# A graph network on one core: one-hots of six tiles in one comparison, and the edge weights multiplied onto the gathered rows

## The chip, the core and the metric

The kernel runs on one core of one Trainium2 chip. The time is the device time of the whole program in microseconds (us), the median of several runs. The engines are named as in the profile: PE is TensorE's matmuls (PEld its weight loads), DVE is VectorE, ACT is ScalarE, POOL is GpSimd, SP is SyncE, which here only issues DMAs.

## The reference

Four graph layers run over 6,250 nodes with 64 features and 206,250 edges that are sorted by destination (`dst`). The change lies in the first layer:

```
pa  = sigmoid(edge_attr @ ps_w.T)          # one weight per edge
msg = pa * (x * cj)[src]                   # the row of the source node, scaled
h   = segment_sum(msg, dst, 6250) * ci     # summed at the destination
x   = layernorm(x + h)
```

The three layers behind it (a two-step SAGE convolution, a sum over both directions of the edges, and a sum followed by two linear maps) need the same sums over edges. The kernel writes them as products with count matrices, which it builds while it does the first layer.

## The kernel before, in words

The nodes are cut into 50 blocks of 125. A *turn* handles two blocks, an even and an odd one, and there are 25 turns (`TURNS`). After the turns come five passes that multiply features by the stored count matrices; neither the diff nor the prediction touches them.

In a turn each engine runs a list of 25 steps, `for g in range(GR)` in its `build_turn`. The engines are tied by semaphores only, so one engine can be some steps ahead of another.

- DVE builds one-hots. For every second step it compares keys with a ramp: `KOH` and `LOH` (`one_hot`, L655), and from step 10 on also `KWH`, which is `KOH` times weights (`weighted`, L665). Between these it places other work: at step 3 and step 20 the products of edge features for a later turn (`dot_of`, L619 and L622), at steps 4, 6, 8, 10 and 13 the weighted one-hots `OHW` of the even block's edges (`weights_of_edges`, L681; the table `OHAT` sets the steps), at step 15 the keys of the next turn (`make_keys`, L599 to L609), at steps 16 and 17, 21 and 23 the layer norm of the turn before.
- PE multiplies the one-hots into counts (`windows`, L1574 and L1577), turns finished count blocks (L1587), sums the odd block of the turn before (`odd_rows`, L1597), and at steps 12, 14, 16, 18 and 20 sums the even block: `G` (gathered rows) times `OHW`, six tiles of 128 edges each time (`even_rows`, L1619; table `OUTAT`).
- POOL gathers. In `prepare` it first fetches the keys of the next turn (`slots_of`: `KS`, then `PW`), then 30 tiles of source rows into `G` in five groups of six (`rows_of`). All of these are indirect DMAs (L975). Group r may start only when PE has used group r of the present turn (`ow_used`).
- ACT copies sums out of PSUM, SP moves the large tiles to and from memory.

`G`, `OHW` and the keys `KS` and `PW` have one buffer each. So three engines follow each other in a ring: PE's first `even_rows` of a turn frees `G`; POOL then gathers 30 tiles and, behind them on its own queue, `KS` and `PW`; DVE's `make_keys` at step 15 of the next turn waits for these two; what DVE builds after step 15 is what PE waits for late in the turn; and from there PE works its way to the `even_rows` of the turn after.

The weights `pac` come from DVE's products and ACT's sigmoid of the turn before, `dlc` is the destination of each edge less the first node of the block. `iota_f` is the ramp 0 to 127 in f32.

Of the kernel before, what the change touches and what calls it, by code (L numbers as in the profile page):

```python
# [12 lines left out]
ALU = mybir.AluOpType  # L13
# [3 lines left out]
P = 128  # L17
N, E, D = 6250, 206250, 64
# [36 lines left out]
TURNS = NB // 2  # L55
OG = 5
GR = BN // OG
# [3 lines left out]
FD = 2 * FT  # L61
DT = BN - FT
K2 = 2 * NB
LG = 6
LR = -(-GT // LG)
# [3 lines left out]
TRO = {0: 0, 2: 1, 4: 2, 6: 3, 8: 4, 9: 5, 10: 6}  # L69
TRE = {13: 0, 15: 1, 17: 2, 19: 3, 21: 4, 22: 5, 23: 6}  # L70
OHAT = {4: 0, 6: 1, 8: 2, 10: 3, 13: 4}
OUTAT = {12: 0, 14: 1, 16: 2, 18: 3, 20: 4}
ODDAT = {g: (6 * (g - 2) - max(0, g - 7), 6 * (g - 1) - max(0, g - 6)) for g in range(2, 11)}

# [50 lines left out]
def build(nc, x_t, cj_t, ci_t, src, dst, samples, edge_attr, ps_w, w1, b1, w2, b2, w3, w3o, b3s, b3i, b3o,  # L125
# [16 lines left out]
    with ExitStack() as ctx:  # L142
        def sb(name, shape, dt, c=ctx):
            return c.enter_context(nc.sbuf_tensor(name, shape, dt))

        def sem(name):
            return ctx.enter_context(nc.semaphore(name))
# [3 lines left out]
        iota_f = sb("iota_f", [P, P], F32)  # L151
# [47 lines left out]
        with ExitStack() as lay0:  # L199
            OHW = sb("OHW", [P, LR * LG, BN], F32, lay0)  # L200
# [9 lines left out]
        dlc = sb("dlc", [P, GT], F32)  # L210
        pac = sb("pac", [P, BT], F32)
# [38 lines left out]
        with ExitStack() as lay0:  # L250
# [5 lines left out]
            G = sb("G", [P, GT, D], F32, lay0)  # L256
# [64 lines left out]
        key_made, key_tr, keys_out, kpf_used = sem("key_made"), sem("key_tr"), sem("keys_out"), sem("kpf_used")  # L321
# [11 lines left out]
        tr_out = sem("tr_out")  # L333
        ow_ready = sem("ow_ready")
        ow_used = sem("ow_used")
        at_stored = [sem("at_stored0"), sem("at_stored1")]
        a_stored = [sem("a_stored0"), sem("a_stored1")]
        a_free = a_stored[1]
        rows_in = [sem(f"rows_in{r}") for r in range(LR)]
# [20 lines left out]
        def cnt_after(g):  # L360

            return g + 1 + (1 if g >= MID else 0)
# [5 lines left out]
        def tiles_of(r):  # L368

            return min(LG, GT - r * LG)  # L370
# [22 lines left out]
        def need(e, s, v):  # L393

            if not isinstance(v, int) or v > 0:
                e.wait_ge(s, v)
# [4 lines left out]
        def _(e):  # L401
            st = Count(dve_step)

            def step(ins, wait=True):
                v = st(ins)
                if wait:
                    e.wait_ge(dve_step, v)
                return v
# [102 lines left out]
            dotr = Count(dot_ready)  # L511
# [64 lines left out]
            ohr, owr = Count(oh_ready), Count(ow_ready)  # L576
            mvr, x3r = Count(mv_ready), Count(x3_ready)
            evr, odr = Count(even_taken), Count(odd_taken)
            kpr = Count(kpf_used)

            def at(t, j):
                return t[:, bass.ds(j, 1), :].rearrange("p a d -> p (a d)")
# [1 line left out]
            def loop(trips, body, counts, grow):  # L584

                with e.Fori(0, trips) as i:
                    for c, n in zip(counts, grow):
                        c.enter(i, n)
                    body(i)
                    for c in counts:  # L590
                        c.leave(trips)
# [56 lines left out]
            def one_hot(to, g, n, col, width):  # L648


                full = [P, n, width // 2, 2]
                s0 = slot_of(g)
                twos = iota_key[:, 0:width].rearrange("p (c s) -> p c s", s=2).unsqueeze(1).to_broadcast(full)
                want = kl[:, col * BN + OG * g:col * BN + OG * g + n, :].unsqueeze(2).to_broadcast(full)
                return e.tensor_tensor(to[:, s0:s0 + n, :].rearrange("p t (c s) -> p t c s", s=2), twos, want, ALU.is_equal)  # L655
# [20 lines left out]
            def weights_of_edges(i, r):  # L676

                need(e, ow_used, LR * (i - 1) + r + 1)
                for q in range(tiles_of(r)):
                    t = r * LG + q  # L680
                    ins = e.tensor_scalar(OHW[:, t, 0:FD], iota_f[:, 0:FD], dlc[:, t:t + 1], pac[:, t:t + 1], ALU.is_equal, ALU.mult)  # L681
                owr(ins)

            def build_turn(i, first=False, last=False):

                e.wait_ge(keys_out, i + 1)
                need(e, oh_ready, GR * i)
                flat = KPF[:, 0:2 * BN].unsqueeze(2).to_broadcast([P, 2 * BN, 2])
                step(e.tensor_copy(kl[:, :, :], flat))
                for g in range(GR):  # L690
                    if g % 2 == 0:
                        m = min(2, GR - g)
                        need(e, win_ready, GR * i + (g - 4 if 6 <= g < GR - 1 else min(g - 5, 0)))
                        v = step(one_hot(KOH, g, m * OG, 0, K2), False)
                        ins = one_hot(LOH, g, m * OG, 1, P)
                        if g + m > SPLIT:
                            e.wait_ge(dve_step, v)
                            ins = weighted(g, m * OG)
                        ohr(ins, m)
                    if g == 1:  # L700
                        e.wait_ge(dst_in, 16 * (i + 1))
                        step(e.tensor_scalar(dlc[:, :], dstc[:, :], base[:, bass.ds(2 * i, 1)], None, ALU.subtract))  # L702
                        e.sem_inc(dlc_made, 1)
                    if g == 3 and not last:
                        dot_of(1, i + 1)
                    if g == 8:
                        planes()
                    if g in OHAT:
                        if OHAT[g] == 0:
                            e.wait_ge(sig_ready, 2 * i + 2)  # L710
                        weights_of_edges(i, OHAT[g])
                    if g == 15 and not last:
                        make_keys(i + 1)
                    if g in (16, 17) and not first:
                        rows_stats(i - 1, g - 16)
                    if g == 20 and not last:
                        dot_of(0, i + 1)
                    if g in (21, 23) and not first:
                        rows_done(i - 1, (g - 21) // 2)

            make_keys(0)
            build_turn(0, first=True)
            loop(TURNS - 2, lambda i: build_turn(i + 1), (st, mvr, x3r, evr, odr, dotr, ohr, owr, kpr),
                 (1 + (GR + 1) // 2 + 1 + 2 * 2 + 2 * 1 + 2 * 3 + 1 + 11, 2, 2, 1, 1, 2, GR, LR, 1))
            build_turn(TURNS - 1, last=True)
            for b in range(2):
                rows_stats(TURNS - 1, b)
# [794 lines left out]
        def _(e):  # L1522

            e.wait_ge(dve_step, V["masks"])
            for g in range(TCOLS):
                for c in range(SCOLS):
                    ins = e.matmul(PS[:, 0, g:g + 1], masks[c][:, g * P:(g + 1) * P], ones_b[:, :], start=c == 0, stop=c == SCOLS - 1)
# [5 lines left out]
            for c in range(2):  # L1533
                ins = e.transpose(PS[:, 7, P + c * D:P + (c + 1) * D], W4a[:, c, :], ident_f[0:D, 0:D])
# [4 lines left out]
            for c in range(2):  # L1539
                ins = e.matmul(PS[:, 7, 3 * P:3 * P + D], b4w[:, c, :], W4b[:, c, :], start=c == 0, stop=c == 1)  # L1540
# [6 lines left out]
            for k, frm in enumerate((starts_at, late_at, firsts, gaps[:, 1, 0:BN], gaps[:, 0, 0:BN], gaps[:, 0, BN:2 * BN])):  # L1547
                rows = DT if k == 1 else BN
                ins = e.transpose(PS[0:rows, 0, k * TURNS:(k + 1) * TURNS], frm, ident_f[0:TURNS, 0:TURNS])
# [61 lines left out]
            def even_rows(i, r):  # L1611

                if r == 0:
                    need(e, even_flat, i)
                e.wait_ge(rows_in[r], 16 * tiles_of(r) * (i + 1))
                e.wait_ge(ow_ready, LR * i + r + 1)
                for q in range(tiles_of(r)):
                    t = r * LG + q
                    ins = e.matmul(PS[0:D, 6, 0:FD], G[:, t, :], OHW[:, t, 0:FD], start=t == 0, stop=t == GT - 1)  # L1619
                ins.then_inc(ow_used, 1)  # L1620

            def build_turn(i, first=False, last=False):

                for g in range(GR):
                    windows(i, g)
                    if g in TRO and not first:
                        if g == 0:
                            e.wait_ge(cnt_out, CNT * i)
                        turn_blocks(i - 1, 1, TRO[g])
                    if g in ODDAT and not first:  # L1630
                        if g == 2:
                            e.wait_ge(keys_out, i + 1)
                        odd_rows(i - 1, *ODDAT[g])
                    if g in OUTAT:
                        even_rows(i, OUTAT[g])
                    if g in TRE:
                        if g == MID + 1:
                            e.wait_ge(cnt_out, CNT * i + cnt_after(MID) - 1)
                        turn_blocks(i, 0, TRE[g])
                    if g == SPLIT + 1 and not first:  # L1640
                        turn_rows(i - 1)
                    if g == 18 and not last:
                        need(e, even_taken, i)
                        need(e, odd_taken, i)
                        turn_keys(i + 1)
# [158 lines left out]
```

## Time and profile before

| | us |
|---|---|
| median of three runs (2227.6 to 2230.0) | 2228.83 |
| the profiled execution's own time | 2213.99 |
| its span, first to last instruction | 2212.3 |
| DVE busy, whole span | 1664.1 (75%) |
| PE busy, whole span | 1889.0 (85%) |
| POOL busy, whole span | 982.8 (44%) |
| OHW one-hots on DVE (L681), 750 instructions | 201.9 |

The profile cuts the span into 40 slices of 55.3 us. In slices 5 to 25, where the turns are, DVE stands at 9 tenths or more, while it stands at 3 to 7 later. The turns start at the rows `CAST kl<-KPF` (L689), one in each turn; a line of the trace gives the start, the duration, the engine, the line of the kernel, the operation and what it writes and reads, and in brackets the idle time ahead of it with what ended that. A row "x6" merges six instructions: its duration runs from the start of the first to the end of the last, and on DVE a next instruction can start some 0.08 us before the one ahead has ended.

### The profile page before, as it was taken

What the parts mean: (1) busy time and instruction counts of PE and PEld (TensorE: products, weight loads), DVE (VectorE), ACT (ScalarE), POOL (GpSimd) and SP (SyncE); (2) the same over time, 40 slices, a digit from 0 to 9 for tenths busy, and PEclk for the clock granted to TensorE, in tenths of its full rate; (3) what the DMA queues carried; (4) which work ended last, traced back from release to release, by engine and by line L of the source; (5) the groups of instructions that cost most, each with busy time, mean ns of one, the idle gap of its engine ahead of it and who ended that gap; (6) DMA issues with size and microseconds to landing.
All of it is one profiled execution on the core that took longest, in us unless ns stands there. A gap on an engine that the chain in (4) does not pass through costs nothing.

```text
span 2212.3 us, 54852 instructions
## 1 busy us (share of the span) xinstructions
PE 1889.0 (85%) x17515; PEld 1415.3 (64%) x17515; DVE 1664.1 (75%) x3718; ACT 1201.2 (54%) x2727; POOL 982.8 (44%) x846
## 2 busy tenths in 40 slices
PE   1027888888888888888888888889999999999998
PEld 1027777777777777777777777745555555555555
DVE  5768999999999999999999999455566744443332
ACT  0017777777777777777777777656665500111111
POOL 3537667777777777777777777000000000000001
PEclk9999888888888888888888899999999999999999
DMA  3434443444444444444444444277676698888985
GB/s 116 92 87 125 121 121 121 126 136 134 139 122 122 134 132 140 132 122 121 122 140 127 144 124 123 77 298 276 262 276 254 259 313 276 289 272 243 298 283 141
DMA packets 232165, 383.94 MB, mean 174 GB/s; under 512 B 61306, under 2 KB 170385, under 8 KB 228653
## 3 DMA queue, kind: packets, MB, share of 16 engines
q1 hardware_dynamic: 202858, 352.37, 46.8%
q0 software_dynamic: 29248, 30.84, 7.5%
q8 instruction: 30, 0.49, 0.1%
q14 instruction: 29, 0.24, 0.0%
HBM read 296.55 MB, written 86.48 MB: 173 GB/s over the span
## 4 chain that ended last, share of the span: by engine, by line
DVE 41%; PE 35%; issue 15%; ACT 3%; POOL 2%; DMA 2%; DVEq 1%; SPq 0%; ACTq 0%; POOLq 0%
PE PS L1714 27%; DVE KWH L665 8%; DVE OHW L681 7%; DVE LOH L655 5%; DVE KOH L655 5%; DVE ea L619 5%; PE PS L1697 2%; PE PS L1597 2%; POOL G L975 2%; ACT spare L1476 2%; PE PS L1689 1%; PE PS L1574 1%; DMA wst_dram<-below 1%; PE PS L1587 1%; POOL EW L975 1%
## 5 line engine op out<-in xcount | busy, mean ns | idle before, releaser
L975 POOL DMA_INDIRECT G<-y_dram,srcc x750 | 850.7, 1134 | 326.0 <-issue 215.1
L1714 PE MATMUL PS<-ring,XB 125*128 125x500 fp8e4 (+1 forms) x3250 | 693.6, 368 | 2.3 <-issue 2.3
L1357 ACT ACTIVATE pairs<-PS 128x500 fp8e4<-128x500 f32 (+1 forms) x650 | 397.7, 623 | 307.9 <-PE PS L1574 209.6
L1574 PE MATMUL PS<-KOH,LOH 128*128 128x100 f16 x3125 | 415.9, 226 | 148.6 <-DVE KWH L665 108.1
L1714 PEld LDWEIGHTS PS<-ring,XB 125*128 125x128 f16 x3250 | 318.4, 99 | 316.0 <-issue 4.5
L1574 PEld LDWEIGHTS PS<-KOH,LOH 128*128 128x128 f16 x3125 | 267.6, 107 | 226.7 <-issue 157.5
L1063 POOL DMA_DIRECT2D out<-OUTS x12 | 15.9, 1323 | 805.3 <-DVE OUTS L892 749.9
L1597 PE MATMUL PS<-W,Y 125*64 125x140 f32 x2500 | 371.2, 301 | 0.0
L1386 ACT ACTIVATE pairs<-PS 125x1024 fp8e4<-125x1024 f32 (+1 forms) x350 | 326.6, 933 | 20.2 <-PE PS L1587 20.1
L1597 PEld LDWEIGHTS PS<-W,Y 125*64 125x64 f32 x2500 | 312.0, 145 | 24.2 <-issue 4.1
L1577 PE MATMUL PS<-KWH,LOH 128*128 128x100 f16 x3500 | 312.2, 223 | 0.0
L1577 PEld LDWEIGHTS PS<-KWH,LOH 128*128 128x128 f16 x3500 | 267.4, 106 | 0.0
L655 DVE TENSOR_TENSOR LOH<-iota_key,kl 128x1280 f16<-128x1280 f16 (+1 forms) x325 | 257.4, 792 | 0.0
L1587 PE MATMUL PS<-ident_b,pairs 128*128 128x128 bf16 x2500 | 227.8, 240 | 26.8 <-ACT pairs L1386 25.6
L665 DVE TENSOR_TENSOR KWH<-KOH,ph 128x1000 f16<-128x1000 f16 (+1 forms) x400 | 227.1, 608 | 0.0
L655 DVE TENSOR_TENSOR KOH<-iota_key,kl 128x1000 f16<-128x1000 f16 (+1 forms) x325 | 212.6, 654 | 15.8 <-DVE dlc L702 5.1
L1375 ACT ACTIVATE W<-PS 128x500 f32<-128x500 f32 x350 | 210.3, 601 | 0.0
L681 DVE TENSOR_SCALAR OHW<-iota_f,dlc,pac 128x110 f32<-128x110 f32 x750 | 201.9, 361 | 3.0
L1587 PEld LDWEIGHTS PS<-ident_b,pairs 128*128 128x128 fp8e4 x2500 | 173.8, 108 | 37.4 <-issue 37.3
L1619 PE MATMUL PS<-OHW,G 128*64 128x110 f32 x1500 | 170.8, 264 | 0.0
L1454 ACT ACTIVATE AGT<-PS 128x500 f32<-128x500 f32 (+1 forms) x65 | 37.1, 571 | 242.9 <-PE PS L1714 239.3
L1476 ACT ACTIVATE spare<-ring 125x500 fp8e4<-125x500 fp8e4 (+1 forms) x260 | 152.6, 590 | 0.8 <-issue 0.8
(218 smaller groups left out, 1726.2 us busy)
## 6 DMA issues: line engine op xcount, KB each, us to landing
ring<-at_dram SPq DMA_DIRECT2D x240, 640.0 KB, 5.3
at_dram<-pairs SPq DMA_DIRECT2D x50, 800.0 KB
a_dram<-pairs SPq DMA_DIRECT2D x50, 768.0 KB
ring<-a_dram SPq DMA_DIRECT2D x60, 640.0 KB, 5.1
ea<-edge_attr SPq DMA_DIRECT2D x26, 1216.0 KB
ea<-edge_attr SPq DMA_DIRECT2D x26, 960.0 KB
G<-y_dram,srcc POOLq DMA_INDIRECT x750
ring<-at_dram SPq DMA_DIRECT2D x20, 320.0 KB, 3.4
```

What stands on the lines that cost most here:

```text
L655: return e.tensor_tensor(to[:, s0:s0 + n, :].rearrange("p t (c s) -> p t c s", s=2), twos, want, ALU.is_equal)
L665: ins = e.tensor_tensor(KWH[:, c, s0:s0 + t1 - t0, :].rearrange("p t (c s) -> p t c s", s=2), hot, w, ALU.mult)
L681: ins = e.tensor_scalar(OHW[:, t, 0:FD], iota_f[:, 0:FD], dlc[:, t:t + 1], pac[:, t:t + 1], ALU.is_equal, ALU.mult)
L975: e.indirect_dma_start(out=to, out_offset=None, in_=table, in_offset=bass.IndirectOffsetOnAxis(ap=index, axis=axis)).then_inc(s, 16)
L1357: e.activation(to, frm, ACT.Copy, scale=CSC, saturate=False).then_inc(cnt_out, 1)
L1375: e.activation(W[:, :, q0 + lo - FD:q0 + n - FD], frm, ACT.Copy, scale=1.0 / PSC).then_inc(w_out, 1)
L1386: e.activation(slot, frm, ACT.Copy, saturate=False, accum_out=degc[:, b, n:n + 1]).then_inc(tr_out, 1)
L1574: ins = e.matmul(PS[:, g % 2, at], LOH[:, t, :], KOH[:, t, :], start=True, stop=True)
L1577: ins = e.matmul(PS[:, 2 + g % 2, at], LOH[:, t, :], KWH[:, c, t, :], start=c == 0, stop=c == 1)
L1587: ins = e.matmul(banks[:, k, :], slots[:, b, h * PITCH:(h + 1) * PITCH], ident_b[:, :], start=True, stop=True)
L1597: ins = e.matmul(PS[0:D, 7, 320:320 + 2 * DT], Y[:, h, :], W[0:BN, h, :], start=h == 0, stop=h == NB - 1)
L1714: ins = e.matmul(sums, XB[:, PLANE[p], h, 0:P], moving, start=h == 0, stop=h == NB - 1)
```

## The change

Before, each of the 30 tiles of a turn had one `tensor_scalar` on 110 columns that compared the ramp with the tile's destinations and multiplied by the edge weight in one instruction. Now one `tensor_tensor` compares six tiles at once and yields plain ones and zeros, with no weight in them. The weights are multiplied instead onto the gathered rows `G`, in place, by a second `tensor_tensor` for each six tiles (`rows_times`). It has a table of its own, `SCAT`, at steps 6, 8, 10, 13 and 16, and it waits for the gather to land. PE's `even_rows` waits for that product (`rows_scaled`) in place of the gather. The wait for the sigmoid moves with the weights from step 4 to step 6.

```diff
+SCAT = {6: 0, 8: 1, 10: 2, 13: 3, 16: 4}
...
             def weights_of_edges(i, r):
 
                 need(e, ow_used, LR * (i - 1) + r + 1)
-                for q in range(tiles_of(r)):
-                    t = r * LG + q
-                    ins = e.tensor_scalar(OHW[:, t, 0:FD], iota_f[:, 0:FD], dlc[:, t:t + 1], pac[:, t:t + 1], ALU.is_equal, ALU.mult)
-                owr(ins)
+                n = tiles_of(r)
+                full = [P, n, FD]
+                owr(e.tensor_tensor(OHW[:, r * LG:r * LG + n, 0:FD], iota_f[:, 0:FD].unsqueeze(1).to_broadcast(full),
+                                    dlc[:, r * LG:r * LG + n].unsqueeze(2).to_broadcast(full), ALU.is_equal))
+
+            def rows_times(i, r):
+
+                n = tiles_of(r)
+                e.wait_ge(rows_in[r], 16 * n * (i + 1))
+                rows = G[:, r * LG:r * LG + n, :]
+                rsr(e.tensor_tensor(rows, rows, pac[:, r * LG:r * LG + n].unsqueeze(2).to_broadcast([P, n, D]), ALU.mult))
...
                     if g in OHAT:
-                        if OHAT[g] == 0:
+                        weights_of_edges(i, OHAT[g])
+                    if g in SCAT:
+                        if SCAT[g] == 0:
                             e.wait_ge(sig_ready, 2 * i + 2)
-                        weights_of_edges(i, OHAT[g])
+                        rows_times(i, SCAT[g])
...
-                e.wait_ge(rows_in[r], 16 * tiles_of(r) * (i + 1))
+                e.wait_ge(rows_scaled, LR * i + r + 1)
                 e.wait_ge(ow_ready, LR * i + r + 1)
```

DVE's list in the middle of a turn, steps 10 to 14, as it stood before (a number, the line, the operation, what it writes and reads; the REGISTER_ALU rows issue waits):

```order
224 L655 TENSOR_TENSOR KOH<-iota_key,kl 128x1000
225 L655 TENSOR_TENSOR LOH<-iota_key,kl 128x1280
227 L665 TENSOR_TENSOR KWH<-KOH,ph 128x500 x2
229 L681 TENSOR_SCALAR OHW<-iota_f,dlc,pac 128x110 x6
231 L655 TENSOR_TENSOR KOH<-iota_key,kl 128x1000
232 L655 TENSOR_TENSOR LOH<-iota_key,kl 128x1280
234 L665 TENSOR_TENSOR KWH<-KOH,ph 128x1000 x2
236 L681 TENSOR_SCALAR OHW<-iota_f,dlc,pac 128x110 x6
238 L655 TENSOR_TENSOR KOH<-iota_key,kl 128x1000
```

The same steps of the changed kernel:

```order
232 L657 TENSOR_TENSOR KOH<-iota_key,kl 128x1000
233 L657 TENSOR_TENSOR LOH<-iota_key,kl 128x1280
235 L667 TENSOR_TENSOR KWH<-KOH,ph 128x500 x2
237 L683 TENSOR_TENSOR OHW<-iota_f,dlc 128x6x110
238 L691 TENSOR_TENSOR G<-G,pac 128x384
240 L657 TENSOR_TENSOR KOH<-iota_key,kl 128x1000
241 L657 TENSOR_TENSOR LOH<-iota_key,kl 128x1280
243 L667 TENSOR_TENSOR KWH<-KOH,ph 128x1000 x2
245 L683 TENSOR_TENSOR OHW<-iota_f,dlc 128x6x110
246 L691 TENSOR_TENSOR G<-G,pac 128x384
248 L657 TENSOR_TENSOR KOH<-iota_key,kl 128x1000
```

In place of six one-input instructions stand two two-input ones, and from step 8 to step 15 the list now holds two-input instructions only, without a break. Further down, on DVE behind step 16 of the changed kernel, the last product stands ahead of the layer norm's rows:

```order
276 L657 TENSOR_TENSOR KOH<-iota_key,kl 128x1000
277 L657 TENSOR_TENSOR LOH<-iota_key,kl 128x1280
279 L667 TENSOR_TENSOR KWH<-KOH,ph 128x1000 x2
280 L691 TENSOR_TENSOR G<-G,pac 128x384
282 L631 SCALAR_TENSOR_TENSOR Z<-PS,ci,XS 125x64
```

Before, nothing stood between KWH and Z there; the OHW work of a turn all stood ahead of step 15, and one fifth of the new multiplications now stands behind it.

## Rows read from the trace of the kernel before

**Rows 1.** Timeline of DVE, one turn (700.01 to 751.22); columns: start us, us.
```profile
700.01 0.42 DVE L689 CAST kl<-KPF 128x500 f16<-128x500 f32 x1
...
710.38 1.57 DVE L681 TENSOR_SCALAR OHW<-iota_f,dlc,pac 128x110 f32<-128x110 f32 x6
...
722.24 0.82 DVE L655 TENSOR_TENSOR LOH<-iota_key,kl 128x1280 f16<-128x1280 f16 x1
722.97 1.26 DVE L665 TENSOR_TENSOR KWH<-KOH,ph 128x1000 f16<-128x1000 f16 x2
724.15 1.72 DVE L681 TENSOR_SCALAR OHW<-iota_f,dlc,pac 128x110 f32<-128x110 f32 x6
...
728.29 0.21 DVE L599 CAST KF<-KS 125x128 f32<-125x128 int32 x1
...
747.36 1.26 DVE L665 TENSOR_TENSOR KWH<-KOH,ph 128x1000 f16<-128x1000 f16 x2
...
751.22 0.42 DVE L689 CAST kl<-KPF 128x500 f16<-128x500 f32 x1
```
**Rows 2.** Waits of PE, 150 to 1280 us: total us, times, longest.
```profile
PE PS L1574 <- DVE KWH L665: 97.4, 46, 7.3
```
**Rows 3.** Timeline of PE around the same turn.
```profile
728.24 1.35 PE L1619 MATMUL PS<-OHW,G 128*64 128x110 f32 x12
...
748.85 0.26 PE L1574 MATMUL PS<-KOH,LOH 128*128 128x100 f16 x1 [3.27 <-DVE KWH L665]
```
**Rows 4.** Timeline of POOL, same turn and start of the next PW.
```profile
717.35 0.99 POOL L975 DMA_INDIRECT G<-y_dram,srcc  x1 [0.31 <-issue]
718.64 2.42 POOL L975 DMA_INDIRECT G<-y_dram,srcc  x1 [0.30 <-issue]
...
722.62 2.68 POOL L975 DMA_INDIRECT KS<-src_p,kidx  x1 [0.31 <-issue]
725.61 0.94 POOL L975 DMA_INDIRECT PW<-pa_dram,pidx  x1 [0.30 <-issue]
730.39 0.96 POOL L975 DMA_INDIRECT G<-y_dram,srcc  x1 [3.84 <-PE PS L1619]
...
776.83 0.94 POOL L975 DMA_INDIRECT PW<-pa_dram,pidx  x1 [0.30 <-issue]
```
**Rows 5.** The tile PW: issue to landing, minimum, median, maximum.
```profile
DMA to landing us min/median/max: 2.3/2.5/10.5
```
**Rows 6.** Groups by shape on DVE: count, busy us, mean ns, idle before.
```profile
L681 DVE TENSOR_SCALAR OHW<-iota_f,dlc,pac 128x110 f32<-128x110 f32 x750 | 201.9, 361 | 3.0
L619 DVE TENSOR_TENSOR ea<-ea,psw 128x1216 f32<-128x1216 f32 x48 | 66.1, 1418 | 0.0
L619 DVE TENSOR_TENSOR ea<-ea,psw 128x960 f32<-128x960 f32 x48 | 53.3, 1152 | 0.0
...
L467 DVE TENSOR_TENSOR EW<-EW,thr 128x1408 f32<-128x1408 f32 x1 | 1.6, 1626 | 0.0
```
**Rows 7.** The POOL line's forms: durations in ns, minimum, median, maximum.
```profile
L975 POOL DMA_INDIRECT G<-y_dram,srcc x750: 940/992/3599, 66.3 to 1383.6; - x188
L975 POOL DMA_INDIRECT KS<-src_p,kidx x25: 1192/2684/2697, 112.6 to 1336.8; - x25
```
**Rows 8.** Timelines of two early turns: DVE, DVE, PE, POOL, POOL.
```profile
216.53 0.23 DVE L599 CAST KF<-KS 125x128 f32<-125x128 int32 x1 [5.94 <-DMA PW<-pa_dram,pidx]
...
235.59 1.26 DVE L665 TENSOR_TENSOR KWH<-KOH,ph 128x1000 f16<-128x1000 f16 x2
...
265.76 1.35 PE L1619 MATMUL PS<-OHW,G 128*64 128x110 f32 x12
...
267.93 0.98 POOL L975 DMA_INDIRECT G<-y_dram,srcc  x1 [9.64 <-PE PS L1619]
...
312.10 0.94 POOL L975 DMA_INDIRECT PW<-pa_dram,pidx  x1 [0.30 <-issue]
```
**Rows 9.** One stretch: length, busy us of PE, PEld, DVE, ACT, POOL, then PE's granted clock.
```profile
697.40:700.00 2.60, 2.37 (x27) 2.37 (x28) 2.24 (x9) 1.20 (x4) 1.99 (x3) 0.50 0.89 340
```

More of the change, by code:

```diff
@@ L335, in build @@
         ow_used = sem("ow_used")
+        rows_scaled = sem("rows_scaled")
         at_stored = [sem("at_stored0"), sem("at_stored1")]
@@ L578, in _ @@
             evr, odr = Count(even_taken), Count(odd_taken)
-            kpr = Count(kpf_used)
+            kpr, rsr = Count(kpf_used), Count(rows_scaled)
             def at(t, j):
@@ L722, in _ @@
             build_turn(0, first=True)
-            loop(TURNS - 2, lambda i: build_turn(i + 1), (st, mvr, x3r, evr, odr, dotr, ohr, owr, kpr),
-                 (1 + (GR + 1) // 2 + 1 + 2 * 2 + 2 * 1 + 2 * 3 + 1 + 11, 2, 2, 1, 1, 2, GR, LR, 1))
+            loop(TURNS - 2, lambda i: build_turn(i + 1), (st, mvr, x3r, evr, odr, dotr, ohr, owr, kpr, rsr),
+                 (1 + (GR + 1) // 2 + 1 + 2 * 2 + 2 * 1 + 2 * 3 + 1 + 11, 2, 2, 1, 1, 2, GR, LR, 1, LR))
             build_turn(TURNS - 1, last=True)
```

## The prediction

> **What bounds the kernel now.** I read the strip of busy tenths first: DVE stands at 9 in the slices of the turns and nowhere else, so the change is worth something only there. Then the timeline of DVE through one turn: its turn runs from 700.01 to 751.22, 51.21 us, and what it shows is an engine with no idle time but gaps of 0.1 to 0.2 us between dependent instructions [rows 1]. Then PE's waits: 97.4 us in 46 waits for KWH, two in each turn, the longer one 3.27 us at step 22 [rows 2, 3]. So DVE sets the turn and PE has 3.9 us to spare in it. So far, a microsecond off DVE is a microsecond off the turn.
>
> The view that changes this is POOL's timeline beside DVE's. DVE's `make_keys` (CAST, L599) starts at 728.29, and PW, for which it waits, was issued at 725.61 [rows 1, 4]. PW lands 2.5 us after its issue in the median [rows 5], at 728.11. DVE thus comes 0.2 us after the data: no wait is booked, and hardly any room is left. POOL can't simply start earlier, since it is tied into the ring of the three engines. I walk round it, with the turn of 51.21 us to shift rows from one turn to the next:
> - DVE ends KWH of step 22 at 747.36 + 1.26 = 748.62, a turn earlier at 697.41. PE, which waits for it, reaches the first `even_rows` at 728.24 [rows 1, 3]: 30.83 us.
> - POOL's first gather starts at 730.39 [rows 4]: 2.15 us later (the matmuls and the semaphore).
> - From there to the issue of the next PW, 776.83 [rows 4]: 46.44 us.
> - Landing [rows 5]: 2.5 us.
> - DVE from the CAST at 728.29 to the end of KWH at 748.62 [rows 1]: 20.33 us.
>
> The sum is 102.25 us, and this ring goes through two turns, so it allows a turn of 51.1 us. DVE's own work asks for 51.2. **Two bounds stand 0.1 us apart**, and the change lowers only one of them.
>
> **Removed.** Five batches of six `tensor_scalar`. A batch spans 1.57 us, of which 0.08 overlap with the instruction behind it; the one at 724.15 spans 1.72 [rows 1]. Four times 1.49 and one of 1.64 are 7.6 us a turn. (201.9 us busy over 25 turns would be 8.1 [rows 6]; the overlaps make the difference, and I take 7.6.)
>
> **Added.** No row shows an f32 product of 660 or 384 elements, so I go by the nearest. 1216 elements take 1418 ns and 960 take 1152 [rows 6], 1.04 ns an element on top of a fixed 0.15 us; the comparison of 1408 elements at 1626 ns lies on that line [rows 6]. 660 elements: 840 ns, 384: 553. Less 0.08 us overlap each, five of both are 5 x (0.76 + 0.47) = 6.2 us. Bounds: at half that time per element DVE would save another 2.7 us a turn; with an extra gap of 0.15 us at each of the ten (as behind a wait) it would save 1.5 less, which is nothing. I take 6.2, because three rows on one line price it.
>
> **DVE's bound** goes to 51.21 - 7.6 + 6.2 = 49.8 us, 1.4 less. Ahead of step 15 DVE saves 1.9, since four of the five products stand there; the fifth adds 0.47 behind it.
>
> **The ring's bound.** DVE would now reach the CAST 1.9 us before its old time, and PW isn't there; the 0.2 us of room are gone and the rest becomes a wait on DVE. What is queued behind that wait is all of steps 16 to 24, so PE's late one-hots. The ring's sum changes by three terms:
> - DVE's last leg: +0.47 us, the product at step 16.
> - POOL's leg. A gather takes 0.94 us undisturbed and a KS 1.19 [rows 7], and 0.30 stand ahead of each [rows 4]. Thirty gathers and a KS would then take 30 x 1.24 + 1.49 = 38.7 us; the leg takes 46.4, so 7.7 us are lost. Where: the KS issued at 722.62 takes 2.68 us, 1.49 above its minimum; it started under LOH, and KWH behind that ended at 724.23 [rows 1, 4]. The gather at 718.64 lost 1.48. But the one at 717.35, wholly under the one-input OHW batch, took 0.99 [rows 4]. The change turns 7.6 us of such OHW time into 6.2 us of two-input products. POOL starts an instruction each 1.24 us, some six in 7.6 us. Each of these may lose nothing, or wait out the rest of one product, some 0.25 us, or be held through several as the two long ones were, 1.48. That is 0, 1.5 or 8.9 us. On the other side the leg took only 312.10 - 267.93 = 44.17 us in an early turn, where the instructions fell on other places [rows 8], so it can also be 2.3 shorter. I take +1.5, nearest to what most gathers show.
> - PE's leg. Behind the KWH of step 22 PE runs at a granted clock of 0.50, its 1.2 GHz level, after the 3.27 us idle [rows 3, 9]. In the turn after DVE had waited 5.94 us for PW, PE's leg was 265.76 - 236.85 = 28.9 us and not 30.8 [rows 8]. So a DVE wait may shorten it, by 0 to 1.9; on one such turn I take 0.5.
>
> 102.25 + 0.47 + 1.5 - 0.5 = 103.7, a turn of **51.9 us**, against 51.2. Over 23 turns (the first has no predecessor, the last no successor) that is +15 us. Short and long turns may alternate, as the ring spans two; the mean is what counts.
>
> The other edits cost nothing. PE's wait for `rows_scaled`: the first product stands at step 6, some 13 us before PE's use of it at 728.24; the last, at step 16, some 10 us before step 20. DVE's waits for the gathers lie ahead of the CAST, which waits for a later transfer of the same queue. If that cover went, a product at step 6 that waits would stop everything behind it. The sigmoid ran a turn earlier.
>
> A rule that bears on the POOL term stands in the Trainium skill, "SBUF — State Buffer", section "Who interferes with whom". By it, a VectorE instruction with two SBUF inputs shuts out a GpSimd one that reads SBUF until it is through. The KS row agrees, 2.68 us against 1.19 [rows 4, 7]; by this rule the new products are just the kind that holds POOL, and the sum keeps its +1.5 or more. The same section says that `tensor_scalar` can take a two-port mode that shuts out GpSimd, writes too. By that the removed batches would have held POOL and the leg would shrink, toward the 50.2 us turn below. The 0.99 us gather inside a batch speaks against it.
>
> **Rivals.**
> - *The saving comes through* (0.32). POOL's leg falls to the 44.2 us seen once. Then the ring is 102.25 + 0.47 - 2.3 = 100.4, a turn of 50.2, and with PE's leg at 28.9 it is 49.3, below DVE's 49.8. That is -1.0 to -1.4 us a turn, -23 to -34 us. For it: both short legs exist in the trace. Against: the short leg of POOL came where free OHW time stood, which is gone. It decides at a POOL leg under 46.1 us, or 48 with PE's short leg.
> - *They cancel* (0.11): POOL's leg +1 and PE's -1.5, a turn of 51.1. Within 4.5 us, or 0.2%, which is about what a measurement of this kernel can tell from no change.
> - *POOL is held across the whole train* (0.12). From step 8 to 15 the list is now two-input work without a break. If half of six instructions lose 1.48 us or more, POOL's leg grows by 4.5 to 8.9 and the turn is 53.6 to 55.8: +55 us and more. Place: KS and the last gathers under steps 10 to 14. It decides once POOL hasn't issued KS when step 10 begins.
> - *The products don't cost what I say*: at half their time only DVE's bound falls further, and the ring holds the turn anyway; it changes no sign.
>
> **Numbers.** The sum is against the profiled execution, 2213.99 us (span 2212.3); the median of the runs shown is 2228.83, 15 higher, and I add the difference to that: 2228.8 + 15 = 2244. The forecast, the ring binds and the turn is 51.4 to 53 us (+5 to +41), gets 0.45; with the train slower is 0.57, the same 0.11, faster 0.32. The range reaches down to most of the saving, 2200, and up to the beginning of the train case, 2283. The forecast's own range is 2234 to 2270.
>
> **What would show it.** Right: DVE has idle time ahead of the CAST (L601 now), released by PW, 1 to 3 us in most turns or 3 in each second; the distance from turn to turn is near 51.9; PE's waits for KWH stay near 4 us a turn; gathers under steps 4 to 14 take above 1 us more often. DVE's busy time falls by some 35 us. Wrong: no wait at the CAST and turns of 49.8, with a POOL leg of 44 to 46 us; or products away from 840 and 553 ns; or PE waiting for `rows_scaled`.

## The result and the profile after

The changed kernel takes 2210.12 us in the median of four runs (2208.36 to 2219.55), the kernel before 2229.41 (2227.6 to 2231.66) in four: ratio 0.9922, with a 95% interval of 0.9892 to 0.9951. It is faster, by 0.8%; the forecast was 0.7% slower. Two repeats, shown below and both on one chip, put the ratio at 0.9974 (0.9953 to 0.9995) and 0.9982 (0.9962 to 1.0002). So the gain is small, 0.2 to 0.8%, the last comparison alone can't tell it from nothing, and the first differs from the other two by more than their intervals. Ratios and intervals leave out executions over 1.5% above the fastest of their kernel; that concerns two of ten executions of one variant below, keys_after.

The profiled executions lie the other way round: 2213.99 us for the kernel before, 14 below the shortest of its four above, and 2219.55 for the changed one, the longest of its four. Trace against trace the change costs 5.6 us.

The page of the changed kernel, engines and the chain that ended last:

```profile
PE 1878.3 (85%) x17515; PEld 1401.7 (63%) x17515; DVE 1629.8 (73%) x3218; ACT 1201.7 (54%) x2727; POOL 961.4 (43%) x846
...
PE 48%; DVE 19%; issue 12%; POOL 11%; DMA 4%; ACT 4%; DVEq 1%; SPq 1%; ACTq 0%; POOLq 0%
```

DVE is busy 34 us less (1664.1 before), and the chain now runs through POOL for 11%. The new instructions in the groups by shape (count, busy us, mean ns, idle before):

```profile
L683 DVE TENSOR_TENSOR OHW<-iota_f,dlc 128x660 f32<-128x660 f32 x125 | 105.0, 840 | 2.9
...
L691 DVE TENSOR_TENSOR G<-G,pac 128x384 f32<-128x384 f32 x125 | 68.7, 549 | 0.0
```

840 and 549 ns were priced at 840 and 553 from [rows 6]. What became of DVE's time stands in the waits of the changed kernel, 150 to 1400 us:

```profile
PE PS L1585 <- DVE KWH L667: 100.9, 41, 3.8
DVE KF L601 <- DMA PW<-pa_dram,pidx: 40.5, 14, 6.0
```

DVE now waits 40.5 us in all for PW ahead of `make_keys`; in the kernel before the same wait came to 8.1 us, in an early and in the last turns. A turn with its wait on DVE's timeline, to set beside [rows 1]:

```profile
499.71 0.42 DVE L698 CAST kl<-KPF 128x500 f16<-128x500 f32 x1
...
530.96 0.30 DVE L601 CAST KF<-KS 125x128 f32<-125x128 int32 x1 [4.80 <-DMA PW<-pa_dram,pidx]
...
554.40 0.42 DVE L698 CAST kl<-KPF 128x500 f16<-128x500 f32 x1
```

This turn takes 54.7 us, the next 49.7. POOL in the changed kernel: the first gather of a leg (a leg is one engine's part of the ring), then KS and PW at its end, and further on one PW of another kind (answers to [rows 4]):

```profile
737.51 0.95 POOL L986 DMA_INDIRECT G<-y_dram,srcc  x1 [3.31 <-PE PS L1630]
...
779.93 1.73 POOL L986 DMA_INDIRECT KS<-src_p,kidx  x1 [0.30 <-issue]
781.96 1.38 POOL L986 DMA_INDIRECT PW<-pa_dram,pidx  x1 [0.30 <-issue]
...
932.25 8.29 POOL L986 DMA_INDIRECT PW<-pa_dram,pidx  x1 [1.37 <-DMA pa_dram<-pac]
```

The leg is 781.96 - 737.51 = 44.45 us here, and KS takes 1.73 and no longer 2.68. Over the 20 turns 3 to 22, with the same two starts read for each, the leg's mean is 44.7 us, against 46.4 before. The time that POOL's instructions take in it above their undisturbed 0.94 us (KS 1.19) fell from 7.6 us a leg to 5.8. Before, each of these legs had two instructions that lost 1.48 us or near it; in the changed kernel none of these 20 legs has one.

The landing of PW, on the other hand, got longer. The changed kernel's first trace doesn't tell it, its second one does (again_after below; in [rows 5] the median was 2.5):

```profile
DMA to landing us min/median/max: 2.6/4.5/11.0
```

How long PW takes to land goes with what else is moving. In the kernel before, the stretch from the start of PW to its landing, once in the turn of [rows 1] and once in turn 23, the only late one with a wait for PW (length, busy us of PE, PEld, DVE, ACT, POOL, then PE's granted clock, the busy share of the DMA engines, GB/s):

```profile
725.61:728.11 2.50, 2.50 (x40) 2.31 (x39) 2.50 (x6) 1.73 (x6) 0.94 (x1) 1.00 0.36 87
1339.74:1344.54 4.80, 4.80 (x80) 4.43 (x77) 2.75 (x6) 3.10 (x9) 2.28 (x3) 1.00 0.93 278
```

In the first SP issued the store of the count blocks (`a_dram<-pairs`) at 726.78, 1.17 us behind PW; in the second at 1339.11, 0.63 us ahead of it. In the changed kernel the store at 526.66 followed PW by 0.30 us, and DVE's CAST came 4.6 us behind PW; where it followed by 0.64 us (630.86 and 631.50), the CAST came after 2.55 us. No run varied the stores, so this is seen and not tested.

The row of 8.29 us above is the mechanism of the third rival, once in this trace. DVE at that place:

```profile
932.18 0.84 DVE L683 TENSOR_TENSOR OHW<-iota_f,dlc 128x660 f32<-128x660 f32 x1
932.94 0.55 DVE L691 TENSOR_TENSOR G<-G,pac 128x384 f32<-128x384 f32 x1
...
938.46 1.26 DVE L667 TENSOR_TENSOR KWH<-KOH,ph 128x1000 f16<-128x1000 f16 x2
944.11 0.23 DVE L601 CAST KF<-KS 125x128 f32<-125x128 int32 x1 [4.39 <-DMA PW<-pa_dram,pidx]
```

PW started 0.07 us into a two-input comparison and ended at 940.54, 0.82 us behind the end of the last KWH, 939.72. In that time DVE had run twelve two-input instructions in a row, with no other kind among them.

### The profile page after: what moved, and what is told of

Read it like the earlier page. It is cut to its first block, busy times and chain, and to the rows that moved or that the text cites. A ratio compares the mean times of both kernels' runs of the same rounds, so it can differ in the third digit from the quotient of the medians.

```text
span 2217.9 us, 54468 instructions
## 1 busy us (share of the span) xinstructions
PE 1878.3 (85%) x17515; PEld 1401.7 (63%) x17515; DVE 1629.8 (73%) x3218; ACT 1201.7 (54%) x2727; POOL 961.4 (43%) x846
## 4 chain that ended last, share of the span: by engine, by line
PE 48%; DVE 19%; issue 12%; POOL 11%; DMA 4%; ACT 4%; DVEq 1%; SPq 1%; ACTq 0%; POOLq 0%
PE PS L1725 27%; POOL G L986 10%; PE PS L1608 7%; DVE KWH L667 5%; PE PS L1585 3%; PE PS L1598 3%; PE PS L1708 2%; DVE ea L621 2%; DMA PW<-pa_dram,pidx 2%; PE PS L1588 2%; PE PS L1630 2%; DVE LOH L657 2%; DVE KOH L657 2%; ACT spare L1487 2%; PE PS L1700 1%
## 5 line engine op out<-in xcount | busy, mean ns | idle before, releaser
L986 POOL DMA_INDIRECT G<-y_dram,srcc x750 | 837.6, 1117 | 350.3 <-issue 216.1
L1585 PE MATMUL PS<-KOH,LOH 128*128 128x100 f16 x3125 | 404.7, 222 | 147.0 <-DVE KWH L667 100.9
L1585 PEld LDWEIGHTS PS<-KOH,LOH 128*128 128x128 f16 x3125 | 261.6, 105 | 225.4 <-issue 145.4
L1588 PE MATMUL PS<-KWH,LOH 128*128 128x100 f16 x3500 | 301.5, 219 | 0.0
L1588 PEld LDWEIGHTS PS<-KWH,LOH 128*128 128x128 f16 x3500 | 259.2, 104 | 0.0
L1598 PE MATMUL PS<-ident_b,pairs 128*128 128x128 bf16 x2500 | 219.1, 234 | 40.1 <-ACT pairs L1397 38.9
L1598 PEld LDWEIGHTS PS<-ident_b,pairs 128*128 128x128 fp8e4 x2500 | 166.4, 105 | 51.6 <-issue 50.8
L1630 PE MATMUL PS<-OHW,G 128*64 128x110 f32 x1500 | 175.4, 268 | 0.0
L1630 PEld LDWEIGHTS PS<-OHW,G 128*64 128x64 f32 x1500 | 148.3, 141 | 10.5 <-issue 0.2
```

The lines of the kernel that those rows point to most:

```text
L986: e.indirect_dma_start(out=to, out_offset=None, in_=table, in_offset=bass.IndirectOffsetOnAxis(ap=index, axis=axis)).then_inc(s, 16)
L1585: ins = e.matmul(PS[:, g % 2, at], LOH[:, t, :], KOH[:, t, :], start=True, stop=True)
L1588: ins = e.matmul(PS[:, 2 + g % 2, at], LOH[:, t, :], KWH[:, c, t, :], start=c == 0, stop=c == 1)
L1598: ins = e.matmul(banks[:, k, :], slots[:, b, h * PITCH:(h + 1) * PITCH], ident_b[:, :], start=True, stop=True)
```

## The experiments

Two theories stood against each other. **Ring**: the turn is set by the loop PE, POOL, `make_keys`, and how long POOL's leg is depends on which DVE instructions its gathers happen to meet, so a kernel moves between patterns. **DVE**: DVE's own work sets the turn, and the ring is a detail.

**Both kernels again.** No edit; one more trace and ten or more executions of each.

> The kernel of before once more, for a second trace. Theory 'phase' (the ring PE to POOL to DVE's make_keys bounds; how long POOL's leg is depends on where its instructions fall under DVE's, so one execution can sit in a good or a bad pattern): the first profiled execution of before, 2214 us, was a good pattern and the others, 2227 to 2232, were bad ones, in which the turn is some 0.6 us longer (15 us over 24 turns). Then this trace, if its time is near 2229, shows DVE idle ahead of the CAST of make_keys (L599), 10 to 20 us more in all than the 8 us of the first trace. Rival 'profiling': the profiled execution is shorter for another reason, at the passes behind the turns or at the start; then there is no more wait at the CAST and the turns stand 51.2 apart again.

> The changed kernel once more. Theory 'phase': executions near 2209 have a shorter sum of waits at the CAST than the 39 us of the first trace (2219.6 us), by about the 10 us that they are shorter; POOL's leg stays at 44 to 46 us. Rival: the waits at the CAST are the same and the difference lies elsewhere.

Measured: before, 2221.5 us in the median of 10, ranging from 2215.5 to 2239.5 (its ratio to itself 1.0011, 0.9982 to 1.004); the changed kernel 2214.2 (2200.2 to 2222.6), ratio 0.9974 (0.9953 to 0.9995). The profiled execution of before took 2239.5 this time. Its DVE timeline, from the start of turn 2 to that of turn 24, with one wait between:

```profile
243.07 0.42 DVE L689 CAST kl<-KPF 128x500 f16<-128x500 f32 x1
...
790.56 0.23 DVE L599 CAST KF<-KS 125x128 f32<-125x128 int32 x1 [5.06 <-DMA PW<-pa_dram,pidx]
...
1390.42 0.42 DVE L689 CAST kl<-KPF 128x500 f16<-128x500 f32 x1
```

Its waits for PW over 150 to 1400 us:

```profile
DVE KF L599 <- DMA PW<-pa_dram,pidx: 27.0, 7, 6.2
```

22 turns in 1147.35 us are 52.2 us a turn. In the first trace of the same program these 22 turns, from the CAST at 239.45 to that at 1367.80, took 1128.35 us, 51.3 each, with the 0.2 us of room that the prediction found. The 19 us of difference are the waits for PW: 27.0 against 8.1. The outer parts of the two executions differ by 6.5 us. So the kernel before was already bound by the ring in part of its executions, and the trace I had read was a good pattern of it. POOL's leg isn't what made these waits: behind the first turn it was 46.2 to 46.6 us in the turns with a wait, as in the first trace. What was longer there is the way from the issue of PW to the CAST, 4.4 to 6.6 us where 2.7 had been enough, and in the three worst turns PE's leg, by 0.9. From 784.13, where PW began and was itself held to 2.18 us, to the CAST at 790.56 the DMA engines were 0.92 busy. The changed kernel's second trace (2210.4 us) has 32.5 us of such waits, 8 less than the first and 9 us less time, as the theory had it.

**Keys fetched earlier.** On POOL's queue, KS and PW go ahead of the last group of gathers; two kernels, without and with the change.

```diff
-            def prepare(k, par, loads):
+            def keys_of(k):
...
                 slots_of(k)
+
+            def prepare(k, par, loads, keys=True):
...
                 for r in range(LR):
+                    if r == LR - 1 and keys:
+                        keys_of(k + 1)
                     e.wait_ge(ow_used, LR * (k - 1) + r + 1)
...
```

> The kernel of before, with one thing moved: POOL fetches the keys of the next turn (KS, PW) ahead of the last group of six row gathers and not behind it, some 8 us earlier. DVE's work is unchanged. Theory 'ring': the ring through make_keys is opened, DVE's own 51.2 us a turn is all that is left, no wait on PW in the turns; if the kernel of before loses 15 us to the ring in most executions, this one takes about 2214 us in all of them. Rival 'DVE alone' (the ring never bound the kernel of before): 2229 as before, within 5 us.

> The changed kernel with the same move of KS and PW. Theory 'ring': waits at the CAST go, the turn falls toward DVE's 49.8 us: against keys_before 1.4 us less in each of 24 turns, about 2180 us; if the last product of gathered rows (step 16) now waits for its gather, which lands later by some 3 us, part of it stays lost. Rival 'PE' (PE is the next bound at 51 us with its half-speed stretch): about 2205, no better than the changed kernel by more than 5 us.

Measured: keys_before 2206.8 us, 11.7 less than the kernel before on the same chip, and the spread is small: 2205.6 to 2209.7 in five executions (ratio 0.9943, 0.9921 to 0.9965). No wait for PW is left in the turns, which stand 51.22 us apart:

```profile
646.70 0.42 DVE L689 CAST kl<-KPF 128x500 f16<-128x500 f32 x1
...
697.92 0.42 DVE L689 CAST kl<-KPF 128x500 f16<-128x500 f32 x1
```

The ring was the bound, and with it opened DVE is. It even came out 7 us below what I expected, since the first full turn's wait of 6 us went too. keys_after was expected at about 2180 and missed that: 2225.3 us in the median of all ten, from 2200.3 to 2236.1 (ratio 1.0022, 0.9994 to 1.0049). Its trace, of the fastest execution (2200.3 us), shows turns near 50.0 and, in four of them, this on POOL:

```profile
754.14 8.27 POOL L986 DMA_INDIRECT PW<-pa_dram,pidx  x1 [4.64 <-DMA pa_dram<-pac]
762.72 0.97 POOL L986 DMA_INDIRECT G<-y_dram,srcc  x1 [0.31 <-issue]
```

and among its waits:

```profile
DVE KF L601 <- DMA PW<-pa_dram,pidx: 18.2, 5, 4.4
```

PW now starts when the store of the weights (`pa_dram<-pac`) has landed, and in four turns that is inside the OHW comparison or the product of step 10; all four are held to the end of DVE's row, eleven or twelve instructions, and take 54.2 us. That the slower executions have more such turns is likely, but none of them was traced.

**The row broken.** Five one-element memsets on DVE.

```diff
                         rows_times(i, SCAT[g])
+                    if g in (6, 8, 10, 12, 13):
+                        k = (6, 8, 10, 12, 13).index(g)
+                        e.memset(gap[:, k:k + 1], 0.0)
```

> As keys_after (the changed kernel with KS and PW fetched ahead of the last group of gathers), and on DVE five memsets of one element, behind steps 6, 8, 10, 12 and 13, that break the unbroken row of two-input instructions between step 8 and step 15. The trace of keys_after shows four turns of 54.2 us among turns of 50.0, each with one POOL instruction (the PW gather) of 7.4 to 8.3 us, which ends when DVE's row ends. Theory 'train' (POOL's read is held until DVE comes to an instruction that isn't a two-input one): no POOL instruction above some 3 us, no wait on PW, all turns near 50.4 us (five memsets at up to 0.1 us), 2190 to 2200 us in all executions, a spread under 8 us. Rival (the hold has another cause, such as the large stores under way): holds of 7 us and the spread of 36 us stay.

Measured: 2183.1 us, 2182.6 to 2186.9, ratio 0.9832 (0.9801 to 0.9863). In ratio to before it is 1.9% less than keys_after, for adding five instructions a turn. Its trace (2183.0 us) is 17.3 us shorter than that of keys_after, which is what four turns of 54.2 us instead of 49.9 come to. DVE's timeline, two starts of turns and between them the place where PW was held before:

```profile
635.23 0.42 DVE L699 CAST kl<-KPF 128x500 f16<-128x500 f32 x1
...
654.92 0.55 DVE L692 TENSOR_TENSOR G<-G,pac 128x384 f32<-128x384 f32 x1
655.40 0.68 DVE L658 TENSOR_TENSOR KOH<-iota_key,kl 128x1000 f16<-128x1000 f16 x1
655.42 0.06 DVE L726 MEMSET gap<- 128x1 f32 x1
...
685.14 0.42 DVE L699 CAST kl<-KPF 128x500 f16<-128x500 f32 x1
```

POOL's timeline there:

```profile
654.57 1.25 POOL L990 DMA_INDIRECT PW<-pa_dram,pidx  x1 [3.17 <-DMA pa_dram<-pac]
656.12 1.51 POOL L990 DMA_INDIRECT G<-y_dram,srcc  x1 [0.30 <-issue]
```

The memset lies beside its neighbour and costs no visible time; the turn is 49.9 us. No PW of this trace takes above 1.5 us and no wait for PW is left. In twelve turns PW again began under the comparison or the product of step 10, as the four long ones of keys_after had, and none was held. In the row shown it ended at 655.82, 0.82 us behind the comparison, and so was let go before DVE came to the memset; what is shown is that a broken row has no long holds, and not how the memset does it. The rival (stores under way as the cause of the hold) has no support: no transfer was changed, and holds and spread went.

**The same memsets, the ring left closed.**

> The changed kernel with its own order on POOL and the same five memsets on DVE. It leaves the ring through make_keys closed. Theory 'ring': the ring allows 51 us a turn as before and DVE's added 0.4 us costs nothing; with single holds cut to one segment POOL's leg falls from 44.9 to some 44 us and the time to 2200 to 2212. Rival 'DVE bounds the changed kernel': 5 x 0.08 x 24 = 10 us slower than the changed kernel's 2214.

Measured: 2204.4 us (2201.9 to 2212.6), ratio 0.9923 (0.9901 to 0.9944), with 29.1 us of waits for PW in a trace of 2211.7. The rival expected 10 us more and there are none. That alone doesn't refute it, as the memsets turned out to cost DVE nothing: turns without a wait take 49.7 us with them and without. The waits that are left, and the next two experiments, speak against DVE as the bound.

**DVE's new work cut down.** The product of G on one element of each group only; the weights are left out of the sums.

> The changed kernel with the product of G cut to one element of each group: the edge weights are left out of the sums. DVE's own work falls by another 5 x 0.47 less 5 x about 0.06, some 2.0 us a turn, to 47.7. Theory 'ring': the time hardly follows; the ring's last leg is 0.4 shorter and POOL's leg at most 1 us shorter, so the turn falls by 0.2 to 0.7 us, 5 to 17 us in all, 2197 to 2209, with longer waits at the CAST. Rival 'DVE bounds': 48 us less, about 2165.

Measured: 2194.7 us (2192.8 to 2199.2), ratio 0.9876 (0.9845 to 0.9906). Turns without a wait take 48.1 to 48.3 us, some 1.5 less than the changed kernel's 49.7 (2.0 were expected), or 36 us in 24 turns. The time fell by 15 to 22 us against the changed kernel's medians of 2210 to 2217, far from the 2165 of the rival and 2 us below the range of the ring. A part of the rest stands in the waits, which came to 32.5 and 40.5 us in the changed kernel:

```profile
DVE KF L601 <- DMA PW<-pa_dram,pidx: 46.4, 19, 5.7
```

**Saved time without the new form.** The kernel before, with five tiles of OHW built in each batch and not six.

```diff
-                for q in range(tiles_of(r)):
+                for q in range(tiles_of(r) - (0 if isinstance(i, int) else 1)):
```

> The kernel of before, where in all turns but the first each batch of OHW builds five tiles and not six; the sixth keeps what it held, so a part of the edges gets stale one-hots. DVE's work falls by 5 x 0.25 = 1.25 us a turn, near the 1.4 of the changed kernel, but with the one-input instructions kept. It asks whether the changed kernel's gain comes from DVE's saved time or from the form of the new instructions. Theory 'saved time, most of it returned at the ring': it gains 0 to 20 us on the kernel of before as the changed kernel does (ratio 0.99 to 1.00), with waits on PW of 20 to 45 us in its trace. Rival 'form' (the two-input instructions lengthen POOL's leg and cost a part): it gains clearly more than the changed kernel, 25 us or above.

Measured: **2280.7 us** (2275.2 to 2283.8), ratio 1.0276 (1.0246 to 1.0306). 1.25 us a turn less on DVE made the kernel 61 us slower than the kernel before (2219.4 on this chip). Theory and rival had both expected a gain. It refutes DVE's work as the bound of this variant, and it shows that the effect on POOL can outweigh the time saved. POOL's timeline in its trace:

```profile
368.27 2.17 POOL L975 DMA_INDIRECT G<-y_dram,srcc  x1 [0.30 <-issue]
370.75 3.44 POOL L975 DMA_INDIRECT G<-y_dram,srcc  x1 [0.30 <-issue]
374.50 3.43 POOL L975 DMA_INDIRECT G<-y_dram,srcc  x1 [0.30 <-issue]
```

DVE's at the same place:

```profile
370.78 0.68 DVE L655 TENSOR_TENSOR KOH<-iota_key,kl 128x1000 f16<-128x1000 f16 x1
371.37 0.83 DVE L655 TENSOR_TENSOR LOH<-iota_key,kl 128x1280 f16<-128x1280 f16 x1
372.10 1.27 DVE L665 TENSOR_TENSOR KWH<-KOH,ph 128x1000 f16<-128x1000 f16 x2
373.28 1.33 DVE L681 TENSOR_SCALAR OHW<-iota_f,dlc,pac 128x110 f32<-128x110 f32 x5
```

Its waits for PW:

```profile
DVE KF L599 <- DMA PW<-pa_dram,pidx: 88.5, 13, 9.3
```

The gather at 370.75 starts 0.03 us ahead of KOH and is held through four two-input instructions; it ends at 374.19, once more 0.82 us behind the end of KWH (373.37). The next one starts 0.31 us later, at 374.50, and KOH of the next group at 374.51. The shorter batch has put POOL and DVE in step here: the two gathers meet the start of a row each. Five of this turn lose 1.2 to 2.5 us each, the leg goes to 51 us in such turns, and its mean over turns 3 to 22 to 48.8.

**The last product two steps later**, at step 18, on top of keys_after_gaps.

> As keys_after_gaps, and the last product of G stands at step 18 and not 16, so that it never waits for its gather (in keys_after it waited 2.5 us in all, in 8 turns). Theory: 0 to 3 us less than keys_after_gaps, in all executions. Rival: at step 18 it comes in the way of PE's late one-hots, which PE waits for there, and costs up to 0.47 us a turn, 11 us.

Measured: 2181.6 us (2180.5 to 2183.5), ratio 0.9823 (0.9793 to 0.9852). The 2.5 us of waits for gathers are gone, the intervals overlap with the kernel without it. This version beats the kernel before by 1.8% and, in ratio to it, the changed kernel by 1.0 to 1.6%.

**The changed kernel a third time**, five rounds.

> The changed kernel a third time, for the size of its gain on one more chip. So far the ratio to before was 0.9922 and 0.9974. Theory: again between 0.990 and 0.999, since both kernels move between patterns of the ring; if the gain were DVE's 1.4 us a turn it would be 0.985.

It ran on the same chip as the second time, and not on one more as was meant. Measured: 2217.1 us (2199.1 to 2226.7, 12 executions), before 2219.4; ratio 0.9982 (0.9962 to 1.0002), with 38.9 us of waits for PW.

## Why the prediction was wrong, point by point

- *DVE's own work* was right. 7.6 us removed and 6.2 added were to leave 49.8; turns without a wait take 49.7 (499.71's successor).
- *The ring as the second bound* was right in kind. The walk gave 51.1 us, and moving two gathers off it gave turns without a wait in keys_before. That the CAST would begin to wait, that long and short turns would mix, and that PE's waits would stay near 4 us a turn, all that is in the trace. A gather was to take longer more often; its mean fell, from 1134 to 1117 ns.
- *POOL's leg* is the term that failed. I put it at 46.4 + 1.5; it was 44.7 (and 44.7 again in the second trace). The 1.5 us for short losses under the new products weren't far off: without the two long holds, the losses of a leg rose from 4.6 to 5.8 us. What I had put at nothing is what the shift would take away. The two long holds of 1.48 us [rows 4] sat at fixed places of DVE's stream, and in the changed kernel they are gone, 3.0 us a leg. That they went because a stream 1.4 us shorter moved the gathers to other places is the likely reason; five_of_six, which shortened it by 1.25 us, went the other way, to 48.8. A leg 3.2 us shorter than priced is 1.6 us a turn. I had even seen 44.17 us in an early turn [rows 8] and given it to a rival.
- *Landing* was a second term of the wrong size, in the other direction: 2.5 us [rows 5], but PW issued at 526.36 let the CAST go at 530.96, 4.6 us later; six of the waits in the trace ended 4.3 to 4.8 us behind the issue, and the median landing of the second trace is 4.5. *PE's leg* shortened by 0.4 on average, where I took 0.5.
- *The sum.* 30.4 + 2.15 + 44.7 + 4.5 + 20.8 = 102.6 gives a turn of 51.3, where 103.7 gave 51.9; the trace has 51.5. It came this close by luck, as 3.2 us too much for POOL and 2.0 too little for landing stood against each other. Half a mean ring isn't quite the mean turn either: DVE needs 49.7 in each, so a ring that is short for once gives nothing back.
- *The base* failed too, and it is the larger part of the miss. Trace against trace the forecast was +15 us and the measured difference +5.6, so the terms above account for 9 of the 34 us between 2244 and 2210. The other 25 come from adding a difference between traces to a median. The profiled execution of before lay 15 us under its median and that of the changed kernel 9 us over its own; that one pattern was good and the other bad is chance. The prediction named the 15 us and left them as they were, a term put at nothing without a reason. The second trace of before shows what can stand in them, 19 us more of waits for PW; on the chip of the first comparison no such execution was traced, so there it stays open.
- *The rivals.* The saving came through in part: 2 to 19 us of the 34 in DVE's work, by the three comparisons with before. Two of the three, 2.3 and 4.3 us less, lie within the 4.5 us of *They cancel*, though not by its terms, which had POOL's leg grow. The train is real: once in the first trace (7.35 us above the undisturbed 0.94), once in the second (7.54 us long), and it ruled a variant. It had 0.12 for the changed kernel, where it strikes seldom.

A rule of the Trainium skill bears on this ("SBUF — State Buffer", "Who interferes with whom"): a two-input VectorE instruction and a GpSimd one that reads SBUF shut each other out until the first is through. By that rule alone a gather would lose the rest of one instruction, at most some 1.4 us. The traces agree that it is held, and show more: 7.35 us lost through twelve instructions, and in the turns never past the end of such a row. The measurement decides. The KS row that the prediction took as agreeing shows it already: KS started under LOH, which ended at 723.06, and was held until KWH behind it had ended at 724.23. On `tensor_scalar` shutting GpSimd out, the gather of 0.99 us inside a batch speaks against it for this form.

## What to carry to other kernels

When an engine reads as fully busy, walk the loops that go through it too, and compare their sums with its period; of two bounds within 1% of each other, lowering one buys little unless the other moves too, and the same edit may move it unasked, either way. If the profiled execution and the median differ by more than the effect in question, find out where before forecasting. Small gathers issued from POOL beside long rows of two-input DVE work depend on where each starts. In this kernel it paid to take the critical ones off the loop (earlier in the queue) and to put a one-element memset into the row; the first alone made one kernel faster and the other no faster.

## What the runs showed of the hardware

A POOL gather that meets two-input instructions on DVE can be held for one of them or for a whole row. Inside the turns every long hold of a G or PW gather (7.4 to 8.3 us in the changed kernel and keys_after, 3.3 to 3.4 in five_of_six) ended 0.81 to 0.82 us behind the row's end. With a one-element memset in the rows no such gather took above 2.0 us.

The whole row is the exception. Counted from 240 to 1340 us, with KS and PW, 350 gathers of the changed kernel's first trace began under a two-input one-hot or product with another two-input instruction right behind it, and one of them lost the row; before it was 41 of 231, most of them at two places of the turn (KOH with some 0.2 us left, LOH with 0.4 to 0.45). What decides stays open: other gathers that met LOH with 0.4 us left lost only that rest, and nothing was varied to tell them apart.

PW landed in 2.3 to 2.6 us in the late turns of the kernel before, with the DMA engines 0.33 to 0.39 busy, and in 4.8 in the one at 0.93. Which pattern an execution falls into also stays open.
